# An attention build-up re-ordered: query store split by batch, token norm's roots moved to POOL, one weight cast moved to ScalarE

## What was changed

1. The first value weights' high part (`whi[:, 1]`) is made by ScalarE and not by VectorE, with a semaphore of its own.
2. The token statistics are taken in two steps with two tiles each, the reciprocal roots of all four tiles in one chain of 14 instructions on POOL, and the norm in two later steps with two tiles each; the cast of the query weights' low part comes one step later on POOL.
3. The query store is issued one step earlier, as the first batch's 128 tokens and then the other 384; the first query stack waits for the former alone and comes two steps earlier, the key stacks of the first round are spread over three steps a head and not two, so that fewer of them stand ahead of it. The first write to the score tile, which shares memory with the queries, waits for the whole store.

```diff
-                for part in range(2):
-                    sp.dma_start(q_store[:, part], qparts[:, part].bitcast(F32)).then_inc(q_out, 16)
+                for signal, tokens in ((q_out0, slice(0, P)), (q_out, slice(P, B * P))):
+                    for part in range(2):
+                        sp.dma_start(q_store[:, part, :, tokens], qparts[:, part, :, tokens].bitcast(F32)).then_inc(signal, 16)
...
-                if n == QSTEP + 9:
+                if n == QSTEP + 8:
                     store_queries()
-                if n == QSTEP + 13:
-                    sp.wait_ge(q_out, 32)
+                if n == QSTEP + 11:
+                    sp.wait_ge(q_out0, 32)
                     stack_queries(0)
...
                             if i == 0:
-                                made = max(made, QSTEP + 9 + 2 * h + half)
+                                made = max(made, QSTEP + 9 + 3 * h + half)
...
+                        if q == 2:
+                            sp.wait_ge(q_out, 32)
                         stack_queries(q)
...
+            def tokens_rstd():
...
+                pool.wait_ge(s_mv, B)
+                chained(nc.gpsimd.tensor_scalar(nh[:], mv[:, :, 1], LN_EPS, -0.5, ALU.add, ALU.mult))
+                chained(nc.gpsimd.tensor_scalar(rs[:].bitcast(I32), nh[:].bitcast(I32), -0.5, RGUESS, ALU.mult, ALU.add))
+                for _ in range(3):
+                    chained(nc.gpsimd.tensor_tensor(rt[:], rs[:], rs[:], ALU.mult))
+                    chained(nc.gpsimd.tensor_tensor(rt[:], rt[:], nh[:], ALU.mult))
+                    chained(nc.gpsimd.tensor_scalar(rt[:], rt[:], 1.5, None, ALU.add))
+                    chained(nc.gpsimd.tensor_tensor(rs[:], rs[:], rt[:], ALU.mult))
...
                 if n == QSTEP - 6:
+                    tokens_rstd()
+                if n == QSTEP - 5:
                     pool.wait_ge(s_wq_hi, 1)
...
+            act.wait_ge(s_w[1], 16)
+            nc.scalar.copy(whi[:, 1], wraw[:, 1]).then_inc(s_w_hi1, 1)
             for k in range(KD):
                 ctx_hi(1, k)
...
-            kv_weights_hi(0, 1, wraw)
-            dve.wait_ge(s_w_hi, 2)
+            dve.wait_ge(s_w_hi1, 1)
             nc.vector.tensor_tensor(wlo[:, 1], wraw[:, 1], whi[:, 1].bitcast(F32), ALU.subtract).then_inc(s_w_lo1, 1)
...
+            def tokens_normed(tiles):
+                dve.wait_ge(r_step, 14)
+                for b in tiles:
+                    nc.vector.tensor_scalar(xn0[:, b], x_sb[:, b], mv[:, b, 0:1], rs[:, b:b + 1],
+                                            ALU.subtract, ALU.mult).then_inc(s_xn, 1)
...
+                if p == 0:
+                    dve.wait_ge(q_out, 32)
...
-                if n == QSTEP - 7:
-                    token_statistics()
-                if n == QSTEP - 6:
-                    rstd(mark, lambda value: dve.wait_ge(s_vec, value), range(B))
-                    tokens_normed()
+                if n in (QSTEP - 7, QSTEP - 6):
+                    token_statistics([2 * (n - QSTEP + 7), 2 * (n - QSTEP + 7) + 1])
+                if n in (QSTEP - 4, QSTEP - 3):
+                    tokens_normed([2 * (n - QSTEP + 4), 2 * (n - QSTEP + 4) + 1])
```

More of the change, by code:

```diff
@@ L260, in build @@
         s_x2, s_bo = sem("x_loaded_again"), sem("out_bias_loaded")
-        q_out = sem("q_stored")
+        q_out0, q_out = sem("first_batch_q_stored"), sem("q_stored")
+        s_w_hi1, s_mv, r_step = sem("first_v_weights_hi"), sem("token_moments"), sem("token_rstd_steps")
         s_w_hi, s_w_lo = sem("kv_weights_hi"), sem("kv_weights_lo")
@@ L506, in kv_weights_lo @@
             def kv_weights_lo(a):
-                pool.wait_ge(s_w_hi, 2 + a + 1)
+                pool.wait_ge(s_w_hi, 1 + a + 1)
                 nc.gpsimd.tensor_tensor(wlo[:, a], wraw1[:, a], whi[:, a].bitcast(F32), ALU.subtract).then_inc(s_w_lo, 1)
@@ L547, in _, with chained @@
             ctx_lo(1)
+            def tokens_rstd():
+                count = [0]
+                def chained(ins):
+                    count[0] += 1
+                    ins.then_inc(r_step, 1)
+                    pool.wait_ge(r_step, count[0])
+                pool.wait_ge(s_mv, B)
[6 more added lines that the diff above has]
+                    chained(nc.gpsimd.tensor_tensor(rs[:], rs[:], rt[:], ALU.mult))
             for n in range(-NG - AHEAD, NG * (NI - 1)):
@@ L656, in tokens_transposed @@
                 pe.wait_ge(s_id, 5)
-                pe.wait_ge(s_xn, 1)
+                pe.wait_ge(s_xn, B)
                 for k in range(KD):
@@ L960, in lora_copy @@
                 if j == 0:
-                    act.wait_ge(s_xn, 1)
+                    act.wait_ge(s_xn, B)
                 wait(act, l_out[j % 4], 16 * (j // 4))
@@ L1136, in _, with token_statistics @@
                 nc.vector.tensor_tensor(clo[:, 0, k], craw[:, 0, k], chi[:, 0, k].bitcast(F32), ALU.subtract).then_inc(s_c_lo0, 1)
-            kv_weights_hi(0, 1, wraw)
-            dve.wait_ge(s_w_hi, 2)
+            dve.wait_ge(s_w_hi1, 1)
             nc.vector.tensor_tensor(wlo[:, 1], wraw[:, 1], whi[:, 1].bitcast(F32), ALU.subtract).then_inc(s_w_lo1, 1)
-            def token_statistics():
+            def token_statistics(tiles):
                 dve.wait_ge(s_x, 16)
-                for b in range(B):
+                for b in tiles:
                     seen = mark(nc.vector.bn_stats(stats[:, b], x_sb[:, b]))
[L1145 to L1154, removed]
+                for b in tiles:
+                    dve.wait_ge(s_vec, seen - (len(tiles) - 1) + tiles.index(b))
+                    nc.vector.bn_aggr(mv[:, b], stats[:, b]).then_inc(s_mv, 1)
+            def tokens_normed(tiles):
+                dve.wait_ge(r_step, 14)
+                for b in tiles:
+                    nc.vector.tensor_scalar(xn0[:, b], x_sb[:, b], mv[:, b, 0:1], rs[:, b:b + 1],
+                                            ALU.subtract, ALU.mult).then_inc(s_xn, 1)
             def tokens_low():
```

## What the kernel has to compute

```python
x = x + xattn(_layernorm(x), ctx, ctx, mask, Wq, bq, Wk, bk, Wv, bv, Wo, bo)

def _layernorm(x, axis=-1, eps=1e-05):
    m = jnp.mean(x, axis=axis, keepdims=True)
    v = jnp.var(x, axis=axis, keepdims=True)
    return (x - m) / jnp.sqrt(v + eps)

qh = _split_heads(q @ Wq.T + bq)
kh = _split_heads(k @ Wk.T + bk)
vh = _split_heads(v @ Wv.T + bv)
attn = jnp.einsum('bhqc,bhkc->bhqk', qh, kh) * SCALE      # then mask == 0 -> -inf, softmax over 2048 keys
out = jnp.einsum('bhqk,bhkc->bhqc', attn, vh)            # heads joined, then @ Wo.T + bo
```

## The kernel as it stood

| what | value |
|---|---|
| time, median of 3 | 946.5 us |
| the profiled execution: time, span | 949.53 us, 947.8 us |
| TensorE busy in the span | 853.5 us (90%) |
| TensorE busy in the stretch 140 to 200 us | 60.00 us, granted clock 1.00 |
| VectorE, first token statistics to last norm | starts at 25.49 us, ends at 35.78 us |
| VectorE, cast of the first value weights' high part | 1.79 us, from 11.55 us |
| the same kind of root on POOL, later in the kernel | steps of 0.19 and 0.34 us, starts 0.3 us apart |

### One profiled run, no edit

The page is one execution under the profiler, slowest core; times in us unless marked ns, Lnnn a source line. Parts: engine busy times, 40 slices in busy tenths (PEclk is TensorE's granted clock), DMA queues, the critical chain, the costliest instruction groups (busy, mean ns, idle before and its releaser), DMA issues.

```text
span 947.8 us, 18128 instructions
## 1 busy us (share of the span) xinstructions
PE 853.5 (90%) x6736; PEld 728.0 (77%) x6736; DVE 679.4 (72%) x1424; ACT 531.5 (56%) x889; POOL 425.0 (45%) x392
## 2 busy tenths in 40 slices
PE   5894899999999999899999999999876798578897
PEld 4782788888888898788889888888665677466785
DVE  5773468777777786667687677776988359787766
ACT  2464566666666766566766666665872537322222
POOL 5352338666765563756676574350431132300020
PEclk8898899999999999999999999999999799798999
DMA  9739976878869576488778759645712150022201
GB/s 298 167 103 317 253 215 190 241 192 236 226 192 283 154 185 174 132 231 225 212 228 220 231 158 256 157 105 116 207 38 90 37 209 23 1 90 89 89 1 45
DMA packets 81995, 156.70 MB, mean 165 GB/s; under 512 B 13042, under 2 KB 21234, under 8 KB 81778
## 3 DMA queue, kind: packets, MB, share of 16 engines
q1 hardware_dynamic: 78452, 149.25, 55.5%
q10 hardware_dynamic: 3456, 6.29, 1.9%
HBM read 83.15 MB, written 22.02 MB: 111 GB/s over the span
## 4 chain that ended last, share of the span: by engine, by line
PE 73%; DVE 16%; SPq 3%; issue 3%; DMA 2%; ACT 2%; POOL 1%; DVEq 0%; POOLq 0%; ACTq 0%
PE ps L729 11%; PE ps L717 6%; PE ps L698 6%; PE ps L699 6%; PE ps L700 6%; PE ps L688 6%; PE ps L690 6%; PE ps L689 5%; PE ps L747 4%; PE ps L748 3%; SPq L383 3%; PE ps L793 2%; DVE sm L1202 2%; PE ps L794 2%; PE ps L795 2%
## 5 line engine op out<-in xcount | busy, mean ns | idle before, releaser
L950 ACT CAST pthi<-ps 128x512 f16<-128x512 f32 x256 | 149.8, 585 | 190.2 <-PE ps L729 189.6
L515 POOL TENSOR_TENSOR clo<-craw,chi 128x512 fp32r<-128x512 f32 x124 | 162.2, 1330 | 126.1 <-DVE chi L1100 124.3
L1213 DVE TENSOR_TENSOR ptlo<-ps,pthi 128x512 f16<-128x512 f32 x256 | 173.5, 682 | 4.0 <-ACT pthi L950 3.8
L729 PE MATMUL ps<-ident,sm 128*128 128x128 f32 x1024 | 159.3, 278 | 14.7 <-DVE ptlo L1213 11.5
L698 PE MATMUL ps<-whi,chi 128*128 128x256 f32 x512 | 157.2, 307 | 8.0 <-DVE rest L1188 3.9
L944 ACT ACTIVATE sm<-sm,nb 128x1024 f32<-128x1024 f32 x128 | 147.7, 1154 | 0.2
L699 PE MATMUL ps<-whi,clo 128*128 128x256 f32 x512 | 147.6, 288 | 0.0
L700 PE MATMUL ps<-wlo,chi 128*128 128x256 f32 x512 | 147.4, 288 | 0.0
L729 PEld LDWEIGHTS ps<-ident,sm 128*128 128x128 f32 x1024 | 117.3, 141 | 35.9 <-DVE ptlo L1213 6.4
L688 PE MATMUL ps<-chi,whi 128*128 128x512 f32 x256 | 112.2, 438 | 8.7 <-DVE clo L1136 8.5
L1182 DVE SCALAR_TENSOR_TENSOR kparts<-ps,b_k,kparts 128x512 fp32r<-128x512 f32 x64 | 48.0, 750 | 89.8 <-ACT kparts L906 89.8
(11 more groups left out here) (170 smaller groups left out, 1848.7 us busy)
## 6 DMA issues: line engine op xcount, KB each, us to landing
kst<-kparts SPq DMA_DIRECT2D x384, 128.0 KB, 3.2
craw<-in_ctxT SPq DMA_DIRECT2D x128, 256.0 KB, 4.4
lora_scratch<-x_sb ACTq DMA_DIRECT2D x24, 256.0 KB, 4.3
x_sb<-in_fqT SPq DMA_DIRECT2D x24, 256.0 KB, 3.0
x_sb<-in_fsT SPq DMA_DIRECT2D x24, 256.0 KB, 3.4
x_sb<-lora_scratch SPq DMA_DIRECT2D x24, 256.0 KB, 4.2
w_scratch<-f_hi SPq DMA_DIRECT2D x24, 256.0 KB, 2.2
w_scratch<-x_sb SPq DMA_DIRECT2D x24, 256.0 KB, 2.7
```

The source lines that it names most:

```text
L515: nc.gpsimd.tensor_tensor(clo[:, g % 2, k], craw[:, g % 2, k], chi[:, g % 2, k].bitcast(F32), ALU.subtract).then_inc(s_c_lo, 1)
L729: mm = nc.tensor.transpose(ps[:, 4 + n % TB, ksl(y)], sm[:, h % 2, ksl(4 * t + y)], ident[:])
L950: nc.scalar.copy(pthi[:, n % PTR], ps[:, 4 + n % TB].rearrange("p (y q) -> p y q", y=4)).then_inc(pt_hi, 1)
L1213: nc.vector.tensor_tensor(ptlo[:, n % PTR], ps[:, 4 + n % TB].rearrange("p (y q) -> p y q", y=4), pthi[:, n % PTR], ALU.subtract).then_inc ...
```

## Measured

The edit cost 1.3% of the run time.

The changed kernel is slower: 959.28 us against 948.35 us for the kernel before (medians of 20 runs each), ratio 1.0133, 95% interval 1.011 to 1.0155. A ratio here is taken over runs in the faster of two states alone and a median over all runs, so that it need not be the quotient of the two medians (1.0115). The profiled execution took 965.62 us, its span is 963.6 us.

What follows compares the result with a forecast made beforehand. TensorE was taken to bound the kernel from 140 us on, leaving only the build-up to gain from. Gains 9.5 + 3 + 4.3 + 2 = 19 us, less 2 us for busy transfers, gave 929.5 us, range 922 to 939.

Steps and rivals of the forecast that it cites:

- three key stacks instead of twelve ahead of the loads: Build-up, SyncE's queue: fewer key stacks ahead of the query stack's loads, which should land about when TensorE arrives.
- The wait of 11.5 us for the query stack: TensorE's hole at 84 us before the first score matmul: 1 to 3 us left, plus 3 us of clock; 9.5 + 3.
- ScalarE takes a cast of the first value weights: TensorE's second hole, 2.8 us: idle ScalarE takes VectorE's 1.7 us cast; about 1 us left, 2.5 us from clock; 4.3 gained.
- The token norm's roots on POOL: TensorE's third hole, 3.9 us: fourteen POOL steps take 4 us as before, result needed one step later; 2 us gained.
- Less 2 us for busy transfer engines: Deduction from the 19 us sum: transfers already busy 0.91 from 95.4 to 118 us, and stored in shorter pieces.
- The way to slower: Split store's 512-byte pieces and ScalarE's store waits stretch the full queue; hole returns before second score or first transposes: 950 us.
- The first sentence of the forecast: TensorE busy from 140 us on; only the build-up can give time, and a microsecond saved there should reach the end.

## Afterwards

### Why the prediction was wrong

The main cause of the measured outcome, 1.33% slower, is the spacing of the first round's key stacks at three steps a head. The prediction took this step as pure gain, "three key stacks instead of twelve ahead of the loads", and asked only what stands in front of the query stack, not who waits for the stacks that were put off. ScalarE does: before it overwrites the key buffer with the next round's keys, the old ones must have been copied out. The spacing issues the first half of the last head's stack at step 10, while ScalarE needs it landed at step 9; ScalarE stands 10.2 us, TensorE 8.5 us, and for the next 5 us TensorE is granted half its clock. With two steps a head and the rest of the change kept the ratio was 1.0017 (0.9985 to 1.0048); the spacing alone, in the kernel before, made it 1.0088; with only the last head's stack moved three steps earlier the changed kernel came to 1.0039 (1.0004 to 1.0074), so that this one late stack is some 9 us, by the intervals about 5 to 13, of a loss of 10.9 us by the medians or 12.6 by the ratio.

The other steps of the forecast, which had summed to 19 us of gain, less 2:

- *The wait of 11.5 us for the query stack falls to 1 to 3 us, and 3 us of clock come back.* The wait fell to 0.4 us. The clock did not come back: between 84 and 95.4 us it was 0.72, right behind 4.9 us in which TensorE stood at a low-rank product whose copy sat behind ScalarE's wait for a context load, and from 95.4 to 118 us, around the 11.9 us wait, it was 0.77 against 0.82 before.
- *ScalarE takes a cast of the first value weights: about 1 us of TensorE's 2.8 us wait left, 2.5 us of clock back.* Right, and a little better: no wait is left, and the granted clock from 13 to 22 us rose from 0.62 to 1.00.
- *The token norm's roots on POOL: 2 us gained of a 3.9 us wait.* Wrong in sign. POOL's chain of 14 took 4 us as forecast (24.63 to 28.58 us), but the large subtract that the change puts right behind it ran beside the first norm on VectorE, which took 4.82 us and not 0.54. TensorE's wait grew from 3.9 to 7.1 us. With the subtract held until the norms were done, they took 0.54 us each and the wait was 2.0 us. The trace before had the sign of it: there the same subtract started 3.6 us ahead of the norms, and the first of them took 1.24 us. The Trainium skill, "SBUF — State Buffer", section "SBUF: two separate sides", says that a VectorE operation in a mode that uses both its ports, or with two inputs in SBUF, shares a port pair with GpSimd: whichever starts first has the pair for its whole instruction, and the other is fully blocked. The trace agrees on the length of the block, as the norm ended 0.28 us after POOL's 4.50 us subtract (and 0.28 us after it in the kernel before); that the norm ran in such a mode, and that POOL got the pair first, no row shows: the profile has the norm's start 0.04 us ahead of the subtract's.
- *Less 2 us for busy transfer engines.* The holes that came instead were far larger than this term. From 66 to 107 us these engines were busy 0.89 of the time before and 0.97 with the stacks at two steps, and TensorE's waits moved rather than vanished: 11.5 us at the query stack became 4.8 us at a low-rank product and 8.8 us in front of the first transposes, which began 4.8 us earlier and not some 19. With seven eighths of the low-rank stores taken out those two waits shrank to 1.4 and 5.7 us. But the kernel before gains as well without these bytes (ratio 0.9933, against 0.9895 for the change with two steps, intervals overlapping), and the change's lead at the first transposes is 4.9 us there (99.27 against 104.14 us), as it was 4.8 with whole stores: these bytes hold up either order alike, by some 8 us. By these four traces they are not what kept the lead to 4.8 us; what did, beyond the norm's 3.2 us of added wait, stays open. Why the 4.8 us don't show in the times, a difference of half a per cent, stays open too: one trace for each kernel and intervals of 0.3% either way can't settle it.
- *The way to slower, 950 us: the split store's short pieces bring the hole back in front of the first transposes.* A hole did come back there, of 11.9 us, but not from the pieces: with the store in one piece and three steps a head kept, ScalarE's waits for key stacks were 22.2 us in all, and 20.7 us with it split. The forecast's chance of 0.03 for slower rested on this cause, and the one that acted was not among those it named.

The first sentence of the forecast was that a saving in the build-up reaches the end, because the steady part waits for nothing older than itself. That ground was false: the next round's key writes, in the steady part, wait for the build-up's key stacks, and the 8.5 us wait that came of it begins at 138 us, near the end of the stretch that was looked at. The same sentence had TensorE busy for all of each stretch from 140 us on; in the trace before it was busy 93.20 us from 600 to 700 us, 79.12 from 700 to 800 and 116.41 from 800 to 947, but the change does not touch that part.

### What to carry to other kernels

When a transfer is put off to let another pass, look up who waits for its landing, on every engine, and count the steps: a buffer that is refilled has a reader whose end somebody waits for, and that wait is in the code of the writer, not in the diff. In a build-up where the transfer engines are busy nine tenths of the time, an earlier store can, as here, only move the wait to the next engine that needs a transfer; look at that engine's waits before the hole is counted as gain. An operation moved next to another engine's large one can be slowed by its neighbour: look at what runs beside it in its new place.

### What the runs showed of the hardware that was not expected

- A norm of 128x512 float32 on VectorE took 4.82 us beside a 128x2048 subtract on POOL that took 4.50 us, and 0.54 us alone: held until 0.28 us after its neighbour's end, and counted as busy all that time. In the kernel before a norm that ran into the end of the same subtract took 1.24 us and ended 0.28 us after it.
- Stores issued by ScalarE slow SyncE's transfers: with seven eighths of the former's bytes taken out of the kernel before, the wait for a query stack of SyncE's fell from 11.5 to 7.2 us, and the twelve key stack transfers ahead of it held SyncE's queue for 15.25 us and not 19.74. The Trainium skill, "DMA: Bandwidth & Descriptors", section "Issuing engines are not separate DMA queues", says that transfers started by different engines run on the same 16 DMA engines and interleave; this run agrees in that the ones delay the others.
